# Token block 0 of the gated layers placed ahead of the channel tiles, beside the layer norm

## The chip, the cores and the metric

The kernel runs on all 8 cores of one Trainium2 chip. The batch of 16 sequences is split, two sequences (4096 tokens) to a core; every core runs the same program on its own tokens, with its own copy of the weights, and the cores exchange nothing. The metric is the device time of the slowest core in microseconds. A core has TensorE (PE: matmuls, with PEld for its weight loads), VectorE (DVE), ScalarE (ACT), GpSimd (POOL) and SyncE (SP). SP, ACT and POOL also issue transfers, which all run on the core's 16 DMA engines.

## The reference

```
xn = layernorm(x)                                   # x: [16, 2048, 1024]
x1, x2 = split(xn @ in_proj_w.T + in_proj_b)        # 2048 channels each
u  = silu(causal_conv4(x1) + conv_b)
h_t = dA * h_{t-1} + dB * u_t ;  y_t = sum_n C_n h_t[n]      # 16 states per channel
s  = (y * silu(x2)) @ out_proj_w.T + out_proj_b
g  = silu((silu(xn @ w_gate.T) * (xn @ w_up.T)) @ w_down.T)  # w_*: int32 / 127, hidden 3072
return x + s * g
```

## The kernel before

A core's 4096 tokens are 32 token tiles of 128 (index `q`), 8 pieces of 512 (`p`), or 4 token blocks of 1024 (`nb`). The 2048 channels are 16 channel tiles (`i`); the hidden size 3072 is 24 hidden tiles (`mh`). All work is written out by hand in one program per engine, ordered by semaphores.

1. **Layer norm** (first loop of each engine's program). SP loads x tile by tile, 512 KB in four transfers of 32 partitions each (L349), into 6 slots of `xin`; tile `q` waits until tile `q-6` was normalized. DVE takes the statistics of four tiles (`ln_stats`: two L898, one L901 a tile), ACT makes 1/std of the four (L726, L729), DVE applies it (`ln_apply`, L907, into `xnb`), PE transposes (8 matmuls of 128 columns, L599, into one of two PSUM banks `ps_y`), ACT copies into `xnt` (L733), where all normalized tokens stay. After every four tiles PE runs one piece of `x1` of channel tiles 0 and 1 (8 matmuls of 512 columns each, L498). Before the first tile DVE and ACT compute the table of decay powers (`pr`, 3 MB, L880 and L720) in one piece, which SP writes to DRAM.
2. **First conv**: the causal conv of channel tile 0 as matmuls with diagonal weights (L539, L545), 8 pieces, each taken out by ACT (L699).
3. **Channel tiles**: for each of 16 tiles 8 steps of a Toeplitz product, a chunk scan and outputs, with conv, `x1` of tile `i+2` and `x2` of tile `i` as filler matmuls between (`fillers`). In the last two tiles the fillers are the gate and up matmuls of `mh` 0 to 3 of block 0.
4. **Gated blocks**: for each of 4 token blocks, 24 hidden tiles of gate and up (`gated`, L509: per hidden tile four groups of 8 matmuls, gate and up for two pieces of 512 tokens). ACT takes gate with SiLU into `gat` (L694), DVE multiplies up by it into `hid` (L861). Then `down`: 16 groups of 24 matmuls (L643).
5. **Output projection** and the final combination (L662, L976 to L982), 32 token tiles.

The matmul results of 1, 3, 4 go through two PSUM banks `ps_g` in turn: a group of 8 matmuls waits until the group two before it was taken out by ACT (gate, x1, x2, down) or DVE (up). Weights of 256 KB ("slabs", int32 or float32 in DRAM, cast by the transfer) come by POOL into 4 slots; slab `w+4` is issued when the last matmul of slab `w` is done (L443, L452). `wd`, the down weights, are 24 more such loads, issued once, when the last channel tile's output has been written (L457 to L460); they and `hid` lie in memory that the channel tiles used before.

Of the kernel before, what the change touches and what calls it, by code (L numbers as in the profile page):

```python
# [38 lines left out]
NE = 24  # L39
NXO = 7  # L40
# [19 lines left out]
def gated_rest(nb):  # L60

    return range(4 if nb == 0 else 0, NH)


def gemm_order():

    for p in range(NP):
        yield ("x1", 0, p)
        yield ("x1", 1, p)
# [6 lines left out]
    for nb in range(NB):  # L76
# [13 lines left out]
def ring_order():  # L90
# [3 lines left out]
    for k in range(2):  # L94
        yield ("wt", 0, k)
    for k in range(8):
        yield ("conv", 0, k)
    for k in range(2):
        yield ("s", 0, k)
# [15 lines left out]
def slab_order():  # L115

    yield ("x1", 0)
# [8 lines left out]
    for nb in range(NB):  # L126
# [5 lines left out]
def build_nc():  # L132
# [19 lines left out]
    g_dr = nc.dram_tensor("g_dr", [NQ, 128, 1024], BF16, kind="Internal")  # L152
    x_rows = x.rearrange("b (k t) d -> t (b k) d", t=L)
    out_rows = out.rearrange("b (k t) d -> t (b k) d", t=L)

    with ExitStack() as es:
# [22 lines left out]
        ea = ExitStack()  # L179
        x1h = sbuf(ea, "x1h", [128, 2 * BPC * XH], BF16)  # L180
        w_sb = sbuf(ea, "w_sb", [128, 2 * 2048], BF16)
        wt = sbuf(ea, "wt", [128, 2048], BF16)
        e_sb = sbuf(ea, "e_sb", [128, 2 * 16 * NE], F32)
        f_sb = sbuf(ea, "f_sb", [128, 256], F32)
        h_sb = sbuf(ea, "h_sb", [128, 2 * 1028], BF16)
        d0 = sbuf(ea, "d0", [128, 1024], F32)
        diag = sbuf(ea, "diag", [128, 2 * 512], BF16)

        ep = ExitStack()
        parm = sbuf(ep, "parm_sb", [128, sum(n for _, n in PARM)], F32)  # L190
        xin = sbuf(ep, "xin", [128, 6 * 1024], F32)
        xnb = sbuf(ep, "xnb", [128, 4 * 1024], BF16)
# [36 lines left out]
        x_in = [sem("x_in%d" % k) for k in range(6)]  # L229
# [110 lines left out]
        def sync_program(e):  # L340
            e.dma_start(out=parm[:], in_=parm_dr[:, :]).then_inc(parm_in, 16)
            e.dma_start(out=pack[:], in_=pack_dr[:, :]).then_inc(pack_in, 16)
            e.dma_start(out=pbf[:], in_=pbf_dr[:, :]).then_inc(pack_in, 16)

            def load_x(q):
                if q >= 6:
                    e.wait_ge(xn_done, q - 5)
                for r in range(4):
                    e.dma_start(out=xin[32 * r:32 * r + 32, 1024 * (q % 6):1024 * (q % 6 + 1)],  # L349
                                in_=x_rows[4 * q + r]).then_inc(x_in[q % 6], 16)  # L350

# [13 lines left out]

            load_e(0)
            load_e(1)
            for q in range(12, NQ):
                load_x(q)
# [40 lines left out]

            for q in range(3):
# [27 lines left out]
        def gpsimd_program(e):  # L439
# [14 lines left out]
            first = slab_no["gate", 0, 9]  # L454
            for w in range(first + 4):
                load_slab(w)
            e.wait_ge(xg_out, 16 * NI)  # L457
            for k in range(NH):
                e.dma_start(out=wd[:, 1024 * k:1024 * (k + 1)], in_=wdt[k]).then_inc(wd_in, 16)
# [9 lines left out]
        def tensor_program(e):  # L469
# [124 lines left out]
            e.wait_ge(pack_in, 32)  # L594
            for q in range(NQ):
# [6 lines left out]
                if q % 4 == 3:  # L602
                    in_proj(("x1", 0, q // 4))
                    in_proj(("x1", 1, q // 4))
            w_transpose(0, 0)
            w_transpose(0, 1)
            toeplitz(0, 0)
            for k in range(8):
                conv(0, k)
            states(0, 0)  # L610
# [20 lines left out]
            for nb in range(NB):  # L631
# [4 lines left out]
                if nb == 0:  # L636
                    e.wait_ge(wd_in, 16 * NH)
                e.wait_ge(dve_evac, taken["up", nb, NH - 1, 1])
                for tt in range(8):
                    for half in range(2):  # L640
                        ps = bank_free(("f2", nb, tt, half))
                        for k in range(NH):
# [411 lines left out]
```

## Time and profile before

| | |
|---|---|
| median of 3 runs shown | 2216.53 us (2105.18 to 2348.07) |
| the profiled execution, device time | 2105.83 us |
| its span, first to last instruction, slowest core | 2104.3 us (cores 2095.2 to 2104.3) |
| PE busy | 2010.1 us, 96% |
| DVE, ACT, POOL busy | 924.5, 576.8, 139.6 us |
| chain that ended last | PE 93%, DMA 2%, DVE 2%, ACT 1% |

The profile is of one execution, of the slowest core. Busy time is an engine's time in instructions; matmuls are pipelined and their ends modelled, so that neighbouring ones overlap in the rows. "Waits" name what released an engine; the chain of waits follows the work that ended last back to its start. The granted clock is 1.00 at 2.4 GHz and 0.50 at 1.2 GHz.

### The profile page before, as it was taken

How to read it: one execution, taken by the hardware profiler on the slowest of the kernel's cores; microseconds unless marked ns; L12 is line 12 of the kernel's file. 1: busy time of each engine (PE TensorE's matmuls, PEld its weight loads, DVE VectorE, ACT ScalarE, POOL GpSimd, SP SyncE). 2: the span in 40 equal slices, each digit the busy share in tenths (PEclk: the TensorE clock that was granted, in tenths of full speed). 3: DMA queues.
4: the chain of work that ended last, by engine and by line, in shares of the span. 5: the costliest groups of instructions: out<-in, count | busy, mean ns of one | idle time of the engine just before them, and what ended most of it. 6: DMA issues, size and time to landing. Idle time of an engine off the chain costs nothing.

```text
span 2104.3 us, 41235 instructions; the slowest of 8 cores (2095.2 to 2104.3 us)
## 1 busy us (share of the span) xinstructions
PE 2010.1 (96%) x16512; PEld 988.4 (47%) x16512; DVE 924.5 (44%) x816; ACT 576.8 (27%) x855; POOL 139.6 (7%) x268
## 2 busy tenths in 40 slices
PE   2579999999999999999999999999999999999998
PEld 1345555555555555444444444444444444444443
DVE  6756777777777777732101221012200222016665
ACT  3344444444444444322111121112211121100000
POOL 0000000000000000013100110012100111000000
PEclk8789999999999999999999999999999999999999
DMA  9620111111111112269702553057740554338993
GB/s 215 152 64 16 46 45 36 39 41 36 36 40 36 55 36 51 52 125 153 111 26 50 78 76 58 26 82 113 103 96 26 76 76 70 80 99 242 278 272 110
DMA packets 92427, 180.08 MB, mean 86 GB/s; under 512 B 12754, under 2 KB 39634, under 8 KB 90066
## 3 DMA queue, kind: packets, MB, share of 16 engines
q0 software_dynamic: 38016, 69.22, 22.9%
q1 hardware_dynamic: 38868, 83.04, 14.5%
q10 hardware_dynamic: 15360, 25.18, 3.5%
q8 instruction: 139, 2.28, 0.5%
q14 instruction: 44, 0.36, 0.1%
HBM read 201.51 MB, written 45.09 MB: 117 GB/s over the span
## 4 chain that ended last, share of the span: by engine, by line
PE 93%; DMA 2%; DVE 2%; ACT 1%; issue 1%; SPq 0%; DVEq 0%; ACTq 0%; POOLq 0%
PE ps_g L509 31%; PE ps_g L498 21%; PE ps_g L643 16%; PE ps_y L545 5%; PE ps_g L662 5%; PE ps_y L662 5%; PE ps_y L590 2%; PE ps_y L583 2%; PE ps_t L525 2%; PE ps_y L539 2%; DMA xin<-x 1%; PE ps_y L554 1%; ACT xnt L733 1%; DMA wsl<-wgr 1%; DVE bst L898 0%
## 5 line engine op out<-in xcount | busy, mean ns | idle before, releaser
L509 PE MATMUL ps_g<-xnt,wsl 128*128 128x512 bf16 x3072 | 665.9, 379 | 4.2 <-DVE hid L861 2.3
L498 PE MATMUL ps_g<-xnt,wsl 128*128 128x512 bf16 x2048 | 487.1, 385 | 10.7 <-ACT xnt L733 10.1
L861 DVE SCALAR_TENSOR_TENSOR hid<-ps_g,pack_sb,gat 128x512 bf16<-128x512 f32 x192 | 144.1, 751 | 754.4 <-PE ps_g L509 754.3
L509 PEld LDWEIGHTS ps_g<-xnt,wsl 128*128 128x128 bf16 x3072 | 299.7, 98 | 365.0 <-issue 6.3
L831 DVE TENSOR_TENSOR tsb<-ps_t,pbf_sb 128x2048 bf16<-128x2048 f32 x128 | 293.1, 2290 | 194.6 <-PE ps_t L525 193.1
L643 PE MATMUL ps_g<-wd,hid 128*128 128x512 bf16 x1536 | 332.2, 379 | 4.9 <-DVE hid L861 4.9
L498 PEld LDWEIGHTS ps_g<-xnt,wsl 128*128 128x128 bf16 x2048 | 191.3, 99 | 221.3 <-issue 32.7
L694 ACT ACTIVATE gat<-ps_g,pack_sb 128x512 bf16<-128x512 f32 x192 | 132.0, 687 | 510.2 <-PE ps_g L509 510.2
L643 PEld LDWEIGHTS ps_g<-wd,hid 128*128 128x128 bf16 x1536 | 150.0, 98 | 187.0 <-issue 6.7
L545 PEld LDWEIGHTS ps_y<-diag,x1h 128*128 128x128 bf16 x2048 | 126.0, 98 | 22.3 <-issue 0.3
L545 PE MATMUL ps_y<-diag,x1h 128*128 128x128 bf16 x2048 | 136.1, 220 | 0.0
L683 ACT ACTIVATE sx<-ps_g,pack_sb 128x512 bf16<-128x512 f32 x128 | 88.0, 687 | 163.2 <-PE ps_g L498 163.2
L678 ACT ACTIVATE x1h<-ps_g,pack_sb 128x512 bf16<-128x512 f32 x128 | 87.9, 687 | 161.7 <-PE ps_g L498 161.7
L768 ACT ACTIVATE gst<-ps_g,pack_sb 128x512 bf16<-128x512 f32 x64 | 44.0, 687 | 306.9 <-PE ps_g L643 306.9
L699 ACT ACTIVATE u_sb<-ps_y 128x512 bf16<-128x512 f32 x128 | 76.3, 597 | 91.6 <-PE ps_y L545 91.4
L452 POOL DMA_DIRECT2D wsl<-wgr x96 | 50.6, 528 | 585.9 <-PE ps_g L509 526.8
L599 PE MATMUL ps_y<-pbf_sb,xnb 128*128 128x128 bf16 x256 | 26.1, 272 | 63.4 <-DVE xnb L907 57.4
L662 PE MATMUL ps_g<-xnt 128*128 128x512 bf16 x384 | 84.8, 379 | 0.0
L662 PE MATMUL ps_y<-xnt 128*128 128x512 bf16 x384 | 84.8, 379 | 0.0
L711 ACT ACTIVATE y_sb<-ps_y 128x512 bf16<-128x512 f32 x128 | 76.5, 597 | 12.6 <-PE ps_y L590 11.5
L812 DVE TENSOR_TENSOR vm<-f_sb,e_sb 128x2048 bf16<-128x2048 f32 x32 | 72.9, 2282 | 3.2 <-ACT xnt L733 3.2
L976 DVE TENSOR_TENSOR eac<-ps_y,bob 128x512 f32<-128x512 f32 x32 | 22.1, 692 | 118.5 <-PE ps_y L662 118.5
(66 smaller groups left out, 1101.4 us busy)
## 6 DMA issues: line engine op xcount, KB each, us to landing
wsl<-wgr POOLq DMA_DIRECT2D x96, 256.0 KB, 4.5
wsl<-wur POOLq DMA_DIRECT2D x96, 256.0 KB, 4.5
xin<-x SPq DMA_DIRECT2D x128, 128.0 KB, 4.6
xg_dr<-yt SPq DMA_DIRECT2D x16, 1024.0 KB, 4.0
xnt<-xg_dr SPq DMA_DIRECT2D x12, 1024.0 KB, 13.6
hid<-x SPq DMA_DIRECT2D x68, 128.0 KB, 4.4
out<-hid ACTq DMA_DIRECT2D x68, 128.0 KB, 4.5
wsl<-winr POOLq DMA_DIRECT2D x32, 256.0 KB, 4.3
```

The costliest lines, as they stand in the source:

```text
L498: ins = e.matmul(ps[:, :], w[:, 128 * k:128 * (k + 1)], xnt[:, TOK * k + 512 * p:TOK * k + 512 * (p + 1)], start=(k == 0), stop=(k == NK - 1))
L509: ins = e.matmul(ps[:, :], w[:, 128 * k:128 * (k + 1)], xnt[:, lo:lo + 512], start=(k == 0), stop=(k == NK - 1))
L545: ins = e.matmul(ps[:, 128 * c:128 * (c + 1)], x1_of(i)[:, lo:lo + 128], diag[:, dg:dg + 128], start=False, stop=(tap == 3), skip_group_ch ...
L643: ins = e.matmul(ps[:, :], hid[:, 1024 * k + 128 * tt:1024 * k + 128 * (tt + 1)], wd[:, 1024 * k + 512 * half:1024 * k + 512 * (half + 1)] ...
L662: ins = e.matmul(e_bank(n)[:, :], xgc(s, k)[:, 128 * r:128 * (r + 1)], wout(k)[:, 512 * half:512 * (half + 1)], start=(k == 0), stop=(k == ...
L678: e.activation(to, ps.rearrange("p (t b c) -> p b c t", t=16, b=BPC), AF.Identity, bias=packed["b1s"][:, i:i + 1]).then_inc(act_evac, 1)
L683: e.activation(sx2[:, 512 * p:512 * (p + 1)], ps, AF.Silu, bias=packed["b1s"][:, NI + i:NI + i + 1]).then_inc(act_evac, 1)
L694: e.activation(gat[:, lo:lo + 512], ps, AF.Silu, scale=cns[:, 2:3]).then_inc(act_evac, 1)
L699: e.activation(to, bank(("conv", i, k)).rearrange("p (c d) -> p d c", c=4), AF.Silu).then_inc(ring_act, 1)
L711: e.activation(to, bank(("y", i, st)).rearrange("p (s t) -> p t s", s=4), AF.Identity).then_inc(ring_act, 1)
L831: e.tensor_tensor(to, ps_t[:, :].rearrange("p (k t) -> p k t", t=L), by, ALU.mult).then_inc(tev_done, 1)
L861: e.scalar_tensor_tensor(hid[:, 1024 * mh + 512 * p:1024 * mh + 512 * (p + 1)], ps_g[no[key] % 2][:, :], cns[:, 2:3], gat[:, lo:lo + 512], ...
```

## The change

- Block 0 of the gated layers runs first. PE transposes token tiles 0 to 3, runs gate and up of `mh` 0 and 1 on the first 512 tokens, transposes tiles 4 to 7, runs the same on the second 512, and goes on with `mh` 2 to 23. In `mh` 2 to 13 the transposes of two more token tiles (8 to 31) stand between gate and up. Then come `x1` of channel tile 0, `down` of block 0, the first conv with `x1` of tile 1 between its pieces, and the channel tiles. The last two channel tiles take their fillers from block 1.
- x comes in one transfer per token tile (128 partitions, rows in another order, which the copy into `xnt` undoes), into 8 slots. The first four tiles are issued ahead of the constants; the parameters of the decay table come after tile 7.
- The decay table is made in 8 pieces on DVE and 4 on ACT, which also writes it to DRAM. It, `xin` and `xnb` lie where `hid` and `wd` lie later, hence two waits (`PRK`).
- `wd` is loaded twice: for block 0, and again, as before, after the channel tiles. The first loads of x for the final combination wait until `down` of block 1.

```diff
-            for q in range(6):
-                load_x(q)
+                if q >= 8:
+                    e.wait_ge(xn_done, q - 7)
+                e.dma_start(out=xin[:, 1024 * (q % 8):1024 * (q % 8 + 1)],
+                            in_=x_steps[:, 4 * q:4 * q + 4, :]).then_inc(x_in[q % 8], 16)
...
+            for w in range(12):
+                load_slab(w)
+            for k in range(4):
+                load_wd(k)
+                load_slab(12 + k)
+            for w in range(16, 30):
+                load_slab(w)
+            e.wait_ge(xn_done, NQ)
+            e.wait_ge(ring_done, use["xn", NQ - 1] + 1)
+            for k in range(4, 20):
+                load_wd(k)
+                load_slab(26 + k)
...
+            for key in first_gated():
+                what, nb, mh, p = key
+                if mh == 0 and what == "gate":
+                    for q in range(4 * p, 4 * p + 4):
+                        xn_transpose(q)
+                    e.wait_ge(ring_act, 4 * p + 4)
+                if mh >= 2 and mh < 14 and what == "up" and p == 0:
+                    xn_transpose(2 * mh + 4)
+                    xn_transpose(2 * mh + 5)
+                gated(key)
+            for p in range(NP):
+                in_proj(("x1", 0, p))
+            e.wait_ge(wd_in, 16 * NH)
+            e.wait_ge(dve_evac, taken["up", 0, NH - 1, 1])
+            for tt in range(8):
+                for half in range(2):
+                    down(0, tt, half)
             for k in range(8):
                 conv(0, k)
+                if k == 5:
+                    w_transpose(0, 0)
+                    w_transpose(0, 1)
+                in_proj(("x1", 1, k))
+            toeplitz(0, 0)
...
-                if n == 8 and p == 0:
-                    e.wait_ge(xg_out, 16 * NI)
+                if n == PRK and p == 0:
+                    e.wait_ge(e_out, 64)
```

PE, the start of its program, before: `xnb` is a normalized token tile, `xnt` the transposed ones, `wsl` a weight slab; 32 transposes of four tiles, then two `x1` groups.

```order
L599 MATMUL ps_y<-pbf_sb,xnb 128x128 x32
L498 MATMUL ps_g<-xnt,wsl 128x512 x16
L599 MATMUL ps_y<-pbf_sb,xnb 128x128 x32
L498 MATMUL ps_g<-xnt,wsl 128x512 x16
L599 MATMUL ps_y<-pbf_sb,xnb 128x128 x32
```

The same place in the change, to the first pair of token tiles inside `mh` 3:

```order
L653 MATMUL ps_y<-pbf_sb,xnb 128x128 x32
L564 MATMUL ps_g<-xnt,wsl 128x512 x32
L653 MATMUL ps_y<-pbf_sb,xnb 128x128 x32
L564 MATMUL ps_g<-xnt,wsl 128x512 x48
L653 MATMUL ps_y<-pbf_sb,xnb 128x128 x16
L564 MATMUL ps_g<-xnt,wsl 128x512 x32
L653 MATMUL ps_y<-pbf_sb,xnb 128x128 x16
```

From `mh` 2 on, 16 transposes stand behind every 32 matmuls of gate and up, where 16 matmuls stood behind 32 transposes.

DVE in one hidden tile of the change (`mh` 4): `bst` and `mv` are statistics of a tile of x, `hid` the product of gate and up, `pr` an eighth of the decay table.

```order
L1008 BN_STATS bst<-xin 128x6 x2
L1011 BN_AGGR mv<-bst 128x2
L1008 BN_STATS bst<-xin 128x6 x2
L1011 BN_AGGR mv<-bst 128x2
L972 SCALAR_TENSOR_TENSOR hid<-ps_g,pack_sb,gat 128x512
L1017 TENSOR_SCALAR xnb<-xin,mv,rst 128x1024
L972 SCALAR_TENSOR_TENSOR hid<-ps_g,pack_sb,gat 128x512
L1017 TENSOR_SCALAR xnb<-xin,mv,rst 128x1024
L988 TENSOR_TENSOR pr<-dta,pack_sb 128x768
```

The two `hid` rows, which free PE's banks, stand behind the statistics of two tiles that have to have landed; before, no `hid` row stood among the layer norm's.

ACT in `mh` 4 and the start of `mh` 5 of the change: `gat` is the SiLU of gate, `lnv` and `rst` the 1/std of four tiles (Ln and Exp), `pr` a quarter of the decay table (Exp).

```order
L769 ACTIVATE gat<-ps_g,pack_sb 128x512 x2
L801 ACTIVATE xnt<-ps_y 128x8x128 x2
L793 ACTIVATE lnv<-mv,pack_sb 128x4
L796 ACTIVATE rst<-lnv,pack_sb 128x4
L808 ACTIVATE pr<-pr 128x1536
L810 DMA e_dr<-pr 128x1536
L769 ACTIVATE gat<-ps_g,pack_sb 128x512 x2
L801 ACTIVATE xnt<-ps_y 128x8x128 x2
```

Before, all Ln and Exp of the program stood ahead of the first SiLU; now they stand between SiLUs in `mh` 2, 4, 6, 8 and 10 and before them.

## Rows read from the trace of the kernel before

**Rows 1.** Page, part 2: busy tenths of PE in 40 slices of the span
```profile
PE   2579999999999999999999999999999999999998
```
**Rows 2.** Stages: length; busy PE, PEld, DVE, ACT, POOL; clock, DMA share, GB/s
```profile
0.00:26.20 26.20, 0.00 (x1) 0.03 (x1) 18.23 (x27) 8.64 (x8) 2.46 (x8) 1.00 0.94 226
26.20:139.20 113.00, 65.68 (x408) 36.30 (x408) 76.43 (x125) 46.27 (x63) 1.06 (x2) 0.77 0.63 144
139.20:153.50 14.30, 10.40 (x213) 8.78 (x210) 3.90 (x3) 7.39 (x11) 0.00 (x0) 0.99 0.23 37
```
**Rows 3.** What PE waited for up to 153.5 us: total, times, longest
```profile
PE ps_y L599 <- DVE xnb L907: 57.4, 8, 26.2
PE ps_g L498 <- ACT xnt L733: 10.1, 8, 1.3
```
**Rows 4.** Chain of waits in order of time: start, us, blocks 1 and 2
```profile
1126.55 165.77 PE ps_g L509 x768
1293.66 83.04 PE ps_g L643 x384
1376.70 165.77 PE ps_g L509 x768
```
**Rows 5.** Timeline of the first four token tiles: start, us, engine, instruction
```profile
24.14 0.21 DVE L901 BATCH_NORM_AGGREGATE mv<-bst 128x2 f32<-128x12 f32 x1
25.24 2.98 DVE L907 TENSOR_SCALAR xnb<-xin,mv,rst 128x1024 bf16<-128x1024 f32 x4 [0.89 <-ACT rst L729]
31.77 3.61 PE L498 MATMUL ps_g<-xnt,wsl 128*128 128x512 bf16 x16 [1.26 <-ACT xnt L733]
```
**Rows 6.** Groups of DVE instructions by shape: busy us, mean ns | idle before
```profile
L861 DVE SCALAR_TENSOR_TENSOR hid<-ps_g,pack_sb,gat 128x512 bf16<-128x512 f32 x192 | 144.1, 751 | 754.4 <-PE ps_g L509 754.3
L898 DVE BATCH_NORM_STATS2 bst<-xin 128x6 f32<-128x512 f32 x64 | 40.8, 680 | 16.2 <-DMA xin<-x 15.9 <-DVE cbm L891 0.2
L901 DVE BATCH_NORM_AGGREGATE mv<-bst 128x2 f32<-128x12 f32 x32 | 6.7, 209 | 3.3
L907 DVE TENSOR_SCALAR xnb<-xin,mv,rst 128x1024 bf16<-128x1024 f32 x32 | 23.9, 809 | 13.2 <-ACT rst L729 13.2
L880 DVE TENSOR_TENSOR pr<-dta,pack_sb 128x6144 f32<-128x6144 f32 x1 | 6.6, 6559 | 1.9 <-DMA pbf_sb<-pbf 1.9
```
**Rows 7.** Groups of ACT instructions by shape, and its second table load (timeline)
```profile
L694 ACT ACTIVATE gat<-ps_g,pack_sb 128x512 bf16<-128x512 f32 x192 | 132.0, 687 | 510.2 <-PE ps_g L509 510.2
L733 ACT ACTIVATE xnt<-ps_y 128x1024 bf16<-128x1024 bf16 x32 | 31.2, 1022 | 24.4 <-PE ps_y L599 24.2
L720 ACT ACTIVATE pr<-pr 128x6144 f32<-128x6144 f32 x1 | 5.3, 5323 | 7.7 <-DVE pr L880 7.7
...
138.71 1.93 ACT L703 ACTIVATE wt<-ps_y 128x1024 bf16<-128x1024 bf16 x2
141.64 1.28 ACT L699 ACT_TABLE_LOAD   x1 [1.00 <-PE ps_y L545]
```
**Rows 8.** Timeline of PE in the first conv
```profile
147.00 0.38 PE L539 MATMUL ps_y<-cb,pbf_sb 128*128 128x512 bf16 x1
148.11 0.38 PE L539 MATMUL ps_y<-cb,pbf_sb 128*128 128x512 bf16 x1
153.48 0.59 PE L539 MATMUL ps_y<-cb,pbf_sb 128*128 128x512 bf16 x1 [1.01 <-DVE h_sb L840]
```
**Rows 9.** DMA issues from 0 to 26 us: count, KB each, median us to landing
```profile
xin<-x SPq DMA_DIRECT2D x24, 128.0 KB, 9.7
e_dr<-pr SPq DMA_DIRECT2D x1, 3072.0 KB, 16.6
wsl<-winr POOLq DMA_DIRECT2D x4, 256.0 KB, 11.9
```
**Rows 10.** A stage with two 256 KB weight loads every 3.45 us, columns as in 2
```profile
938.00:1020.00 82.00, 81.50 (x378) 36.91 (x379) 16.52 (x22) 16.51 (x24) 24.48 (x47) 1.00 1.05 157
```
**Rows 11.** Chain of waits, timeline of SP and PE: slabs beside loads of x
```profile
926.82 11.43 DMA wsl<-wgr
...
925.14 7.65 SPq L404 DMA_DIRECT2D xo<-x  x12
...
938.50 6.85 PE L509 MATMUL ps_g<-xnt,wsl 128*128 128x512 bf16 x31 [1.86 <-DMA wsl<-wgr]
```

More of the change, by code:

```diff
@@ L39 @@
 NE = 24
+PRK = 12
 NXO = 7
@@ L75, in gemm_order @@
                     yield at[st, k]
-    for nb in range(NB):
+    for nb in range(1, NB):
         for mh in gated_rest(nb):
@@ L115, in slab_order @@
 def slab_order():
+    for mh in range(NH):
+        yield ("gate", 0, mh)
+        yield ("up", 0, mh)
     yield ("x1", 0)
@@ L125, in slab_order @@
                 yield name
-    for nb in range(NB):
+    for nb in range(1, NB):
         for mh in gated_rest(nb):
@@ L629, in tensor_program @@
                     outputs(i, st)
-            for nb in range(NB):
+            for nb in range(1, NB):
                 for mh in gated_rest(nb):
@@ L640, in tensor_program @@
                     for half in range(2):
-                        ps = bank_free(("f2", nb, tt, half))
-                        for k in range(NH):
-                            ins = e.matmul(ps[:, :], hid[:, 1024 * k + 128 * tt:1024 * k + 128 * (tt + 1)],
-                                           wd[:, 1024 * k + 512 * half:1024 * k + 512 * (half + 1)],
-                                           start=(k == 0), stop=(k == NH - 1))
-                        ins.then_inc(gemm_done, 1)
+                        down(nb, tt, half)
             e.wait_ge(wo_in, 16 * NI)
@@ new lines, in scalar_program @@
+            e.wait_ge(pack_in, 32)
+            rstd(0)
+            for q in range(4):
+                xn_evac(q)
+            rstd(1)
+            e.wait_ge(parm_in, 16)
+            e.activation(tmp1[:], par["al1"], AF.Exp).then_inc(exp_done, 1)
+            e.activation(ed1[:], par["ld1"], AF.Exp).then_inc(exp_done, 1)
+            for mh in range(2):
+                gate_evac(("gate", 0, mh, 0))
+            for q in range(4, 8):
+                xn_evac(q)
+            rstd(2)
+            for mh in range(2):
+                gate_evac(("gate", 0, mh, 1))
@@ L740, in scalar_program @@
+            for p in range(NP):
+                in_proj(("x1", 0, p))
+            for tt in range(8):
+                for half in range(2):
+                    down_evac(0, tt, half)
             for k in range(8):
                 u_evac(0, k)
+                if k == 5:
+                    wt_evac(0, 0)
+                    wt_evac(0, 1)
+                in_proj(("x1", 1, k))
             for i in range(NI):
@@ L755, in scalar_program @@
                     y_evac(i, st)
-            for nb in range(NB):
+            for nb in range(1, NB):
                 for mh in gated_rest(nb):
@@ new lines, in vector_program @@
+            for q in range(4):
+                ln_stats(q)
+            for q in range(4):
+                ln_apply(q)
+            for q in range(4, 8):
+                ln_stats(q)
+            for q in range(4, 8):
+                ln_apply(q)
+            ln_stats(8)
+            ln_stats(9)
+            hid_evac(("up", 0, 0, 0))
+            make_dta()
+            ln_stats(10)
+            hid_evac(("up", 0, 1, 0))
+            ln_stats(11)
+            make_pr(0)
+            ln_stats(12)
```

325 lines of the change are left out of this document (192 added, 133 removed).

## Prediction

> **What bounds the kernel now.** First the page's busy tenths [rows 1]: PE is full from the fourth slice (53 us each) to the end and far from it in the first three. The stages say how much [rows 2]: nothing until 26.2 us, then 113 us with 65.7 busy at a granted clock of 0.77, so mostly at the lower of its two levels. The waits name the releaser [rows 3]: the transposes waited 57.4 us for DVE's normalized tiles, 26.2 of it before the first. The chain of waits from block 1 on is PE without a hole [rows 4]: 165.77 us of gate and up (768 matmuls, 0.2158 us each), then 83.04 of `down`. So PE's work sets everything behind the head, and only the head has time to give. I count to one mark that both kernels have, the first conv matmul of channel tile 1, now at 153.48 us [rows 8]. What lies behind it stays, but for one block, which moves ahead of it: 250.0 us, the distance from block 1's start to block 2's [rows 4]. The change gains if its head, with block 0 in it, reaches the mark before 153.5 + 250.0 = 403.5 us.
>
> **The change, step by step (us from the start of the span).**
>
> *First tiles.* In the first 26 us the DMA engines are 94% busy at 226 GB/s [rows 2]. Four tiles of x (2.1 MB), the constants (0.2) and four slabs (1.05) are 3.3 MB, 15 us at that rate, after some 3 us until bytes flow: landed at 18. Before, parameters came first and DVE made the whole decay table (6.56 us, [rows 6]) ahead of the statistics; this is gone from the front. Statistics of the last tile take 1.5 (two of 0.68, one of 0.21, [rows 6]), ACT's table load 1.3 [rows 7], 1/std 0.9 (24.35 to 25.24, [rows 5]): `ln_apply` starts at 21.7 instead of 25.24. PE began its first full matmul 6.5 us behind that [rows 5]: 28.2.
>
> *Up to `mh` 2.* PE has few things it may do here, since DVE must first go through tiles 4 to 7. DVE: apply 0 to 3 until 24.7 (2.98, [rows 5]), statistics 4 to 7 until 30.7, 1/std, apply until 34.6, statistics 8 and 9 until 37.6, and only then the first `hid` (0.75) until 38.4. PE's fourth group needs that bank: 38.4 to 40.2. Tiles 4 to 7 are transposed next, 5.6 as for 0 to 3, until 45.8. Four more groups take 6.9, and ACT's 1/std of tiles 8 to 11 stands ahead of their first gate with two table loads, which adds about 0.4. `mh` 2 starts at 53.1. Some of the 8 groups run at the lower level, twice as long (13.8 more if all did and nothing hid it, 0 if none); most of that lies beside DVE's chain. I take 2: 55.
>
> *`mh` 2 to 13.* PE needs 32 x 0.2158 = 6.9 and 16 transposes. A conv piece of one 512-column and sixteen 128-column matmuls takes 1.11 [rows 8], so 16 transposes take 0.9: 7.8 for one `mh`. DVE's work beside it: two `hid` 1.5, two statistics 3.0, two applies 1.5 (back to back 0.745 each, [rows 5]), an eighth of the table 0.8 [rows 6]: 6.8, so it fits, by 1.0. ACT in an even `mh`: two gates 1.4, two copies 2.0, 1/std 0.7, a quarter of the table 1.4, two table loads 2.6 [rows 7]; 8.1 in that one and 3.4 in the next. Followed instruction by instruction, the gate behind the second load leaves its bank 0.2 us before PE wants it. Twelve of 7.8 are 93.6. What is open is DMA. In `mh` 3 to 10 (62 us) 16 tiles of x, 16 slabs, 4 loads of `wd` and three quarters of the table move. At 1.74 us for a slab (82 us / 47, [rows 10]), 2.3 for a tile and 10.4 for the table (bytes at 226 GB/s), they need 82 us, 20 too many. At the read rate of rows 10 (0.52 MB in 1.74 us) a tile takes 1.74 as well, the table 7.8, and they need 70, 8 too many, which the lookahead absorbs (a tile is asked for two `mh` ahead less 5.4 us of DVE work, 10.2; a slab three slabs ahead, 10.4). So 0 to 20. I take 4, near the lower end, as the stage of rows 10 kept the DMA engines just as full (1.05) and PE lost nothing in it.
>
> At about 300 GB/s a core this demand is under the share of 358 that the Trainium skill gives a core when both of a pair stream (HBM Reference, Specifications); by that page alone the stall would be 0 and the sum 4 less. No row here reaches 358 over a stage.
>
> End of `mh` 13: 55 + 93.6 + 4 = 152.6.
>
> *`mh` 14 to 23, `x1`, `down`.* 10 x 6.9 = 69.1, 221.7. One slab and one `wd` load per two groups, as in rows 10, where PE lost nothing. `x1` of tile 0 is 64 matmuls, 13.8, 235.5. In it the last `hid` leaves, so `down` waits 0 instead of the 1.3 a block pays today (1293.66 - 1126.55 - 165.77, [rows 4]); 83.0: 318.5.
>
> *First conv with `x1` of tile 1.* Eight pairs of 1.11 [rows 8] and 1.73, and two transposes of W, 0.9: 23.6, 342.1. DVE makes W, V and d0 beside it, under 10 of 23 us. Toeplitz 0, its evacuation (2.3) and the first scan (1.2) stand in line here, where the conv hid the evacuation: 3.8. The mark comes at 345.9.
>
> *Behind the mark.* 2104.3 - 153.5 = 1950.8, less 250.0, is 1700.8. One stall of 1.86 may go: a slab took 11.43 us to land beside 12 loads of x [rows 11], and these loads now come later (0 to 1.9; I take 1.9). End of the span: 345.9 + 1698.9 = 2044.8; the device time of the profiled run is 1.5 above its span: 2046.3, say **2046**, against 2105.8. Of the three runs shown, 2105.18 is like the profiled one; the median, 2216.53, lies 5% higher for no reason that the profile shows, and the forecast is for executions like the profiled one.
>
> **The rivals.**
>
> (a) *DMA sets the pace of `mh` 3 to 10.* DVE stops in the statistics of a tile that has not landed, and both `hid` rows stand behind them. For it: in the first 26 us x took 9.7 and slabs 11.9 to land [rows 9], and 11.43 in rows 11 did stop PE. Against it: today's head idles its DMA (0.63, [rows 2]). With the 20 of the upper end: 2062; with another 10 of late landings 2072.
>
> (b) *A switch of tables costs more than its load.* Behind ACT's last copy, which ended at 140.64, 1.00 us passed before the second load began [rows 7]; the profile puts it down to a matmul. If it belongs to the switch, an even `mh` holds the gate 2.0 - 0.2 = 1.8 too long, five times, and the start three switches: 12 more, 2058. The Trainium skill says that a switch costs some 2.66 us, half of it draining (ScalarE: Activation LUTs, What ACT_TABLE_LOAD costs), and to batch by set, which this change undoes. By that figure it would be an estimated 2.6 late five times, 4 at the start, and about 2063.
>
> (c) *The start chain is longer*: a constant or tile 7 lands late and every step behind it moves. x in one transfer of 128 partitions has no row here. If tile 3 lands at 26, the end of the busy stage of today [rows 2], DVE starts 8 later and PE meets half clock throughout (8 more): 2062.
>
> (d) *Slower than before.* A tile of x is requested when the tile eight earlier is applied, and its statistics stand two `mh` later, less about 5.4 us of DVE work. If landing takes L, one `mh` takes (L + 5.4) / 2 as soon as this is above 7.8, that is, L above 10.2. Equal to before it is at 7.8 + 60 / 12 = 12.8, so L = 20; 2% slower, 102 us, at 16.3, L = 27. The longest landing of the head is 16.6, that of 3 MB [rows 9], which makes 11.0 and 2046 - 4 + 38 = 2080. For it speaks that slabs, x and table writes meet on the same engines; against it that no half-megabyte row comes near 20.
>
> That the change does nothing is no rival: 77 us of PE's idle head and the low clock are in rows 2, and the block's matmuls need nothing that lands later than tile 7.
>
> **How the numbers follow.** Forecast 0.64; (a) 0.15; (b) 0.09; (c) 0.08; (d) 0.04. About 2% is what a measurement of this kernel can tell from no change: 2063.7 and 2147.9. Forecast and (b) lie under 2063.7, and most of (c) and half of (a): 0.80 faster. The rest of (a) and (c), and most of (d), 0.18, are within; 0.02 slower. The range begins where both allowances (2 and 4) are gone and the first tiles land 6 sooner, 2034, and reaches into (a), 2070; (d) and the far end of (a) are left out, about 0.15 with what is below.
>
> **What would show it.** PE's first full matmul at 28, `mh` 2 at 55, the first `x1` at 222, the mark at 346. A clock near 1.00 from 55 on. DVE's waits for x beyond tile 16 in sum under 4 us: more is (a), and landings above 20 are (d). PE waiting for ACT's gate in `mh` 3, 5, 7, 9, 11 is (b). `down` of block 0 without a wait. What would make it wrong most easily is the start, a chain of a dozen steps through four engines, and the unknown landing time of x beside slabs.

## Result, and the profile after

The changed kernel takes 2057.84 us (median of four runs, 2055.95 at best), the kernel before 2160.86 in the same session (2105.01 at best). Two of before's four runs, and one of the change's, were disturbed; the comparison leaves them out and gives a ratio of **0.9772** (95% interval 0.9748 to 0.9795): 2.3% or 48 us faster. The forecast was 2046, a gain of 60. The direction and the way were right, and the time lies in the range; 12 us of the gain did not come. Most of what follows is on these 12.

In the profiled execution the span is 2056.4 us on the slowest core (2046.5 to 2056.4, mean 2050.9). Read against the forecast's own marks:

| stretch | forecast | after, eight cores | mean |
|---|---|---|---|
| PE's first full matmul at | 28.2 | 28.4 to 29.3 | 28.8 |
| `mh` 2 starts at | 55 | 52.5 to 55.7 | 54.6 |
| `mh` 2 to 13 takes | 97.6 (93.6 + 4) | 98.8 to 103.2 | 101.0 |
| `mh` 14 to 23 takes | 69.1 | 69.6 to 70.8 | 70.1 |
| `x1`, `down`, first conv, to the mark | 124.2 | 125.5 | 125.5 |
| behind the mark | 1698.9 | 1697.6 to 1703.2 | 1699.8 |
| end of the span | 2044.8 | 2046.5 to 2056.4 | 2050.9 |

The marks are the starts of the first weight load of each stage in each core's timeline. The mean core is 6.1 us late: 3.4 of it in `mh` 2 to 13, and 1.0, 1.3 and 0.9 in the three stretches behind, less 0.4 at the start. The slowest core is another 5.5 behind the mean one; the sum, made for one core, had no term for that.

The page's busy tenths of PE, its clock and the DMA share in 40 slices: three thin slices at the front in [rows 1] have become one, and the DMA engines are busy through the first four (a slice is 51 us).

```profile
PE   4999999999999999999999999999999999999998
...
PEclk9999999999999999999999999999999999999999
DMA  7989400011111111111133992177631554248994
```

The stages of core 0 (the slowest), columns as in [rows 2]: length; busy PE, PEld, DVE, ACT, POOL; clock, DMA share, GB/s.

```profile
0.00:28.00 28.00, 3.79 (x32) 3.17 (x32) 13.15 (x22) 4.88 (x7) 2.46 (x8) 1.00 0.92 231
28.00:56.00 28.00, 21.82 (x96) 9.57 (x99) 17.96 (x34) 13.15 (x18) 1.59 (x3) 0.88 0.56 145
56.00:88.00 32.00, 31.50 (x191) 16.12 (x193) 26.47 (x46) 20.91 (x27) 6.67 (x12) 1.00 0.98 205
88.00:104.00 16.00, 12.18 (x61) 5.56 (x61) 10.17 (x17) 7.52 (x9) 1.58 (x3) 0.89 1.03 222
104.00:128.00 24.00, 22.66 (x138) 11.48 (x140) 17.95 (x31) 14.16 (x19) 3.22 (x6) 1.00 1.02 264
128.00:152.00 24.00, 23.82 (x145) 12.29 (x146) 11.28 (x18) 14.46 (x18) 3.17 (x6) 1.00 0.70 118
```

Where the layer norm held PE at 65.7 busy of 113 us and a clock of 0.77 [rows 2], PE is now nearly full at 1.00. But from 56 to 128 us the DMA engines are busy at a share of 0.98 to 1.03, and in 88 to 104 PE loses 3.8 of 16 us and some clock. What PE waited for there (50 to 160 us, cores 0 and 3: total, times, longest):

```profile
PE ps_g L564 <- DMA wsl<-wur: 2.9, 1, 2.9
PE ps_g L564 <- DMA wsl<-wgr: 0.9, 2, 0.7
PE ps_g L564 <- ACT gat L769: 0.8, 1, 0.8
PE ps_g L564 <- DVE hid L972: 0.4, 1, 0.4
...
PE ps_g L564 <- DMA wsl<-wgr: 4.1, 3, 2.9
PE ps_g L564 <- DMA wsl<-wur: 4.0, 2, 3.4
```

These are slabs: every one of the eight cores waited 2.6 to 8.1 us for them here. DVE, in the same stretch, waited 3.2 to 6.4 us for x (6.4 on core 0). The DMA issues of 56 to 128 us (count, KB each, median us to landing) stand against [rows 9]:

```profile
xin<-x SPq DMA_DIRECT2D x14, 512.0 KB, 10.5
wsl<-wur POOLq DMA_DIRECT2D x9, 256.0 KB, 8.9
e_dr<-pr ACTq DMA_DIRECT2D x3, 768.0 KB, 10.6
wsl<-wgr POOLq DMA_DIRECT2D x8, 256.0 KB, 9.1
wd<-wdt POOLq DMA_DIRECT2D x4, 256.0 KB, 15.8
```

A slab was asked for about 10.4 us ahead by the prediction's count, and the median landing takes 9 of them; the slabs that PE waited for took much longer, as the experiments show. The timeline of core 0 at the worst place shows the late slab, the late x beside it, ACT's 1/std late in turn, and PE's matmuls behind the gap at 0.30 us each (8 in 2.43), where they take 0.2158 at full clock:

```profile
94.88 2.43 PE L564 MATMUL ps_g<-xnt,wsl 128*128 128x512 bf16 x8 [2.88 <-DMA wsl<-wur]
95.71 1.28 DVE L1008 BATCH_NORM_STATS2 bst<-xin 128x6 f32<-128x512 f32 x2 [3.42 <-DMA xin<-x]
...
97.39 1.28 ACT L793 ACT_TABLE_LOAD   x1 [3.61 <-DVE mv L1011]
```

The 8.0 us by which core 0 exceeds 93.6 in `mh` 2 to 13 are then 5.0 of waits (3.8 slabs, 0.8 ACT, 0.4 DVE), 1.8 of clock (16 us at 0.89) and 1.2 that no wait shows.

### The profile page after: what moved, and what is told of

It reads as the page before. It is cut to its first block, busy times and chain, and to the rows that moved or that the text cites. A ratio compares the mean times of both kernels' runs of the same rounds, so it can differ in the third digit from the quotient of the medians.

```text
span 2056.4 us, 40950 instructions; the slowest of 8 cores (2046.5 to 2056.4 us)
## 1 busy us (share of the span) xinstructions
PE 1982.2 (96%) x16264; PEld 983.8 (48%) x16512; DVE 923.4 (45%) x823; ACT 590.5 (29%) x870; POOL 154.0 (7%) x292
## 3 DMA queue, kind: packets, MB, share of 16 engines
q0 software_dynamic: 41472, 75.52, 25.4%
## 4 chain that ended last, share of the span: by engine, by line
PE 93%; DMA 3%; issue 2%; ACT 1%; DVE 1%; SPq 0%; DVEq 0%; ACTq 0%; POOLq 0%
PE ps_g L564 31%; PE ps_g L553 21%; PE ps_g L660 16%; PE ps_y L600 6%; PE ps_g L737 5%; PE ps_y L737 5%; PE ps_y L645 2%; PE ps_y L638 2%; PE ps_t L580 2%; PE ps_y L594 2%; DMA xin<-x 1%; PE ps_y L609 1%; DMA wsl<-wur 1%; DMA wsl<-wgr 1%; DVE bst L1008 0%
## 5 line engine op out<-in xcount | busy, mean ns | idle before, releaser
L564 PE MATMUL ps_g<-xnt,wsl 128*128 128x512 bf16 x3001 | 673.2, 383 | 18.4 <-DMA wsl<-wur 2.9
L553 PE MATMUL ps_g<-xnt,wsl 128*128 128x512 bf16 x1923 | 451.9, 380 | 13.9 <-issue 6.2
L972 DVE SCALAR_TENSOR_TENSOR hid<-ps_g,pack_sb,gat 128x512 bf16<-128x512 f32 x184 | 138.1, 751 | 618.8 <-PE ps_g L564 618.7
L660 PE MATMUL ps_g<-wd,hid 128*128 128x512 bf16 x1442 | 319.1, 379 | 3.9 <-DVE hid L972 2.4
L660 PEld LDWEIGHTS ps_g<-wd,hid 128*128 128x128 bf16 x1472 | 143.9, 98 | 176.5 <-issue 3.3
L912 DVE TENSOR_TENSOR w_sb<-e_sb 128x2048 bf16<-128x2048 f32 x16 | 36.5, 2283 | 95.5 <-PE ps_g L660 95.5
L490 POOL DMA_DIRECT2D wsl<-wur x96 | 50.8, 529 | 344.9 <-PE ps_g L564 251.8
```

Of the source, the lines that this page charges most:

```text
L490: e.dma_start(out=slab(w), in_=src).then_inc(slab_in[w % 4], 16)
L553: ins = e.matmul(ps[:, :], w[:, 128 * k:128 * (k + 1)], xnt[:, TOK * k + 512 * p:TOK * k + 512 * (p + 1)], start=(k == 0), stop=(k == NK - 1))
L564: ins = e.matmul(ps[:, :], w[:, 128 * k:128 * (k + 1)], xnt[:, lo:lo + 512], start=(k == 0), stop=(k == NK - 1))
L660: ins = e.matmul(ps[:, :], hid_of(nb, k)[:, 128 * tt:128 * (tt + 1)], wd[:, 1024 * k + 512 * half:1024 * k + 512 * (half + 1)], start=(k = ...
L972: e.scalar_tensor_tensor(hid_of(nb, mh)[:, 512 * p:512 * (p + 1)], ps_g[no[key] % 2][:, :], cns[:, 2:3], gat[:, lo:lo + 512], ALU.mult, AL ...
```

## Experiments

The labels are used below as names. All ratios are to the kernel before on the same chip. Where a cause is read from a stretch, it is the mean of the eight cores of the profiled execution.

**The changed kernel again** (`after_copy`), as a yardstick for the rest.

> The changed kernel itself, as the yardstick for the others of this chip. 2054 to 2060 us; mh 2 to the end of mh 13 takes 99 to 103 us on all cores (it is 12 x 7.8 = 93.6 where nothing stalls).

2056.66 us, ratio 0.9769 (0.9755 to 0.9782); `mh` 2 to 13 takes 98.7 to 102.5, mean 100.3. So the stretch repeats.

**Is the gain the overlap?** `e1_seq` keeps block 0 in front and takes the layer norm out of it again:

```diff
-                    for q in range(4 * p, 4 * p + 4):
+                    for q in range(4 * p, 4 if p == 0 else NQ):
                         xn_transpose(q)
...
-                if mh >= 2 and mh < 14 and what == "up" and p == 0:
-                    xn_transpose(2 * mh + 4)
-                    xn_transpose(2 * mh + 5)
```

(with the statistics, 1/std and copies of tiles 8 to 31 moved alike on DVE and ACT).

> The changed kernel, but the whole layer norm of tiles 8 to 31 stands ahead of the second half of mh 0: block 0 is still moved to the front, and its matmuls no longer lie beside the layer norm. Theory (the gain is the matmuls that fill the holes and the low clock of the layer norm): DVE needs 24 x 2.3 = 54 us and waits for 1/std six times, about 62, so mh 2 starts near 107 instead of 53 to 56; behind it mh 2 to 13 takes 83 to 90, so mh 14 begins some 30 to 40 us later and the time is 2085 to 2100, most of the gain lost. Rival (the gain comes from the front: x first, no table, no parameters): stays under 2065.

2099.29 us, ratio 0.997 (0.9958 to 0.9983). `mh` 2 starts at 112.7 (107 expected), `mh` 2 to 13 takes 85.7. Between, core 6, columns as above:

```profile
26.00:54.00 28.00, 16.75 (x110) 9.62 (x107) 21.38 (x42) 15.74 (x22) 0.00 (x0) 0.81 0.68 194
54.00:112.00 58.00, 26.52 (x186) 18.90 (x187) 41.08 (x76) 25.02 (x35) 1.06 (x2) 0.53 0.45 127
```

For 58 us PE does transposes at a clock of 0.53, which is half speed nearly throughout. Without the overlap 42.6 of the 49 us are gone; the move with the new front is worth the other 6.5.

**Is it the front?** `e2_start` and `e2b_start` put only the new front into the kernel before:

```diff
-            e.dma_start(out=parm[:], in_=parm_dr[:, :]).then_inc(parm_in, 16)
-            e.dma_start(out=pack[:], in_=pack_dr[:, :]).then_inc(pack_in, 16)
...
-            for q in range(6):
+            for q in range(4):
                 load_x(q)
+            e.dma_start(out=pack[:], in_=pack_dr[:, :]).then_inc(pack_in, 16)
...
+                if b == 3:
+                    e.wait_ge(pr_done, 1)
+                    e.activation(pr[:], pr[:], AF.Exp).then_inc(e_done, 1)
```

> The kernel before with only the front of the change: x first, parameters and decay table later, made between the layer norm's tiles. Channel tiles and blocks stay where they were. Theory (the gain is block 0 beside the layer norm): the first tiles come some 4 us sooner, the table's 6.6 us of DVE work only moves, so 0 to 5 us are won: 2100 to 2106. Rival (the gain comes from the front alone): 2060 to 2075.

2129.1 us, ratio 1.0111 (1.0093 to 1.0129): slower, which neither the theory nor the rival expected. The waits of SP and DVE (core 7, up to 180 us) name the flaw of the experiment: SP stood 26.4 us before the write of the decay table, with x behind it in its queue.

```profile
SPq L359 <- ACT pr L743: 26.4, 1, 26.4
...
DVE bst L885 <- DMA xin<-x: 44.7, 10, 27.2
```

> As e2_start, with its flaw mended: ACT writes the decay table, so that SP's queue goes on loading x (in e2_start SP waited 26 us for the table with 14 tiles of x behind it). Theory (the front alone gains nothing to speak of, the table's DVE work only moves between the tiles): 2100 to 2112. Rival (the front is where the gain is): 2060 to 2080.

With ACT writing the table: 2111.05 us, ratio 1.0028 (1.0018 to 1.0038). The front alone wins nothing and loses 0.3%, near the upper end of what was expected: PE starts 0.8 us sooner (first wait 25.4 against 26.2, core 5 against [rows 3]), but the table's work then stands between the tiles that PE waits for (60.7 in sum against 57.4). That the front does better in the change, where PE has block 0 to do meanwhile, is argued and not shown: no run has the change without it.

**Are the DMA engines what holds `mh` 2 to 13?** Three runs change the DMA load of `mh` 3 to 10. `e3_wd_late` moves four `wd` loads from `mh` 4 and 5 to `mh` 11 and 12 (so it changes POOL's order too):

```diff
-            for w in range(12):
+            for w in range(26):
                 load_slab(w)
             for k in range(4):
                 load_wd(k)
-                load_slab(12 + k)
-            for w in range(16, 30):
-                load_slab(w)
+                load_slab(26 + k)
```

> The changed kernel, but the first four wd loads go out with slabs 26 to 29 (mh 11 and 12, when the last x is on its way) instead of with slabs 12 to 15 (mh 4 and 5). Theory (the DMA engines are full in mh 3 to 10 and slabs land late): 4 x 1.7 = 7 us of DMA work leave the full stretch, so mh 2 to 13 shrinks by 3 to 7 us, to 94 to 99, and the whole by as much, 2050 to 2054. Rival (ACT's table loads hold the gate): 99 to 103 as before. Rival (DVE waits for x since its transfer is slow by its layout, however free the engines): unchanged within 1 us.

`e5_half_x` halves x from tile 8 on:

```diff
+                n = 1024 if q < 8 else 512
-                e.dma_start(out=xin[:, 1024 * (q % 8):1024 * (q % 8 + 1)],
+                e.dma_start(out=xin[:, 1024 * (q % 8):1024 * (q % 8) + n],
...
```

> The changed kernel, but tiles 8 to 31 of x load only half of their columns (the rest is what the slot held before; the output is another). 24 x 0.9 = 22 us less DMA work, 15 of it in mh 3 to 10. Theory (full DMA engines): mh 2 to 13 falls to 94 to 96, as in e3_wd_late. Rival (slabs are late by the order of POOL's queue, in which wd stands ahead of them): 98 to 103, as in the changed kernel.

`e9_table_twice` adds 3 MB of writes, issued by ACT right behind the first ones:

```diff
                 e.dma_start(out=e_dr[:, lo:lo + 1536], in_=pr[:, lo:lo + 1536]).then_inc(e_out, 16)
+                e.dma_start(out=e2_dr[:, lo:lo + 1536], in_=pr[:, lo:lo + 1536]).then_inc(e_out, 16)
...
```

> The changed kernel, with each quarter of the decay table written to DRAM twice, the second time to a place that nobody reads: 3 MB more DMA in mh 4 to 10, nothing else. Theory (the DMA engines are the limit in that stretch): 3 MB are 8 to 10 us of all sixteen engines (7.8 at 0.52 MB in 1.74 us for two slab loads' bytes, or three quarters to all of 10.4 at 226 GB/s), so mh 2 to 13 grows from 99 to 103 to 106 to 113, and the whole to 2063 to 2070. Rival (late slabs have another cause, as the order of POOL's queue or the casts): 99 to 104, whole unchanged.

The prediction's own demand for `mh` 3 to 10, at 1.74 us for each 256 KB load and each tile and 7.8 for the table, is 20 x 1.74 + 16 x 1.74 + 7.8 = 70.4 us of 62 there are. Against it, the measured stretch (the change's stretch is that of its first profile, its whole time that of `after_copy`):

| run | DMA demand, of 62 us | `mh` 2 to 13, mean (range) | whole |
|---|---|---|---|
| `e5_half_x` | 56.5 (16 half tiles less) | 95.0 (94.5 to 95.4) | 2049.97, one run |
| `e3_wd_late` | 63.4 (four loads less) | 95.0 (94.4 to 96.6) | 2051.26, ratio 0.9745 (0.9731 to 0.9758) |
| the change | 70.4 | 101.0 (98.8 to 103.2) | 2056.66, ratio 0.9769 |
| `e9_table_twice` | 78.2 (three more quarters) | 107.3 (106.3 to 109.9) | 2061.88, one run (2063 to 2070 expected) |

Up to 63 of 62 the stretch is flat at 95.0; the next 7.0 us of demand cost PE 6.0. That is what a full resource looks like, and neither POOL's order nor the table loads changed in `e5_half_x`, where the loss goes all the same. `e9_table_twice` is less clean. Of its 6.3 us over the change, 3.0 are longer waits for slabs (7.4 in sum against 4.4, mean of the eight cores), but 2.4 are longer waits for ACT's gate (2.9 against 0.5), because ACT issues the second write ahead of that gate (on core 5 the table load for the gate of `mh` 5 starts at 84.46, behind that issue from 83.64 to 84.32). Whether the sixteen engines or the memory behind them is what is full, no run separates. PE's waits of 50 to 165 us show both. First `e3_wd_late` (core 7), where no slab appears any more, then `e9_table_twice` (core 5):

```profile
PE ps_g L562 <- ACT gat L767: 1.6, 3, 0.7
PE ps_g L562 <- DVE hid L970: 0.7, 1, 0.7
```

```profile
PE ps_g L565 <- DMA wsl<-wgr: 5.5, 1, 5.5
PE ps_g L565 <- DMA wsl<-wur: 3.1, 2, 1.9
PE ps_g L565 <- ACT gat L770: 2.9, 4, 1.1
PE ps_g L565 <- DVE hid L974: 2.3, 2, 1.2
```

The Trainium skill says that transfers issued by different engines run on the same sixteen and interleave (DMA: Bandwidth & Descriptors, Issuing engines are not separate DMA queues). The runs agree: writes that ACT issued in `e9_table_twice` made the slabs late that POOL issued (waits of 7.4 us against 4.4).

Where the stall falls, the average over 62 us does not tell. From the transposes of one `mh` to those of the next it takes 13.2 us from `mh` 6 to 7 and 8.7 from 7 to 8, and 7.8 to 8.1 elsewhere (mean of the eight cores), so 6.3 of the 7.4 us above 93.6 fall there. PE waits there for the slabs that POOL asks for between and just behind the four `wd` loads. The DMA issues of 80 to 92 us of the change, core 0:

```profile
wsl<-wur POOLq DMA_DIRECT2D x2, 256.0 KB, 15.4
wd<-wdt POOLq DMA_DIRECT2D x2, 256.0 KB, 18.0
wsl<-wgr POOLq DMA_DIRECT2D x2, 256.0 KB, 17.0
```

These four slabs took 14.5 to 17.1 us to land; the six asked for from 56 to 76 us took 6.7 to 9.9. The first of them was asked for at 80.15 and wanted by PE at 92.00 (the row at 94.88 less its wait), 11.9 us later. The slabs of the same place took 8.9 to 9.6 in `e3_wd_late` (core 7) and 8.8 to 12.0 in `e5_half_x` (core 4, same order as the change), both about within that time. So the excess came as a burst beside the `wd` loads and not evenly: by the prediction's prices, an estimate, `mh` 3 to 6 demand 37.4 us of 31 and `mh` 7 to 10 33.0. Whether spacing the four loads out would do as well as moving them was not tried.

**Is it the form of the x transfers?** `e6_four` returns to four transfers of 32 partitions and before's order of rows:

```diff
-                e.dma_start(out=xin[:, 1024 * (q % 8):1024 * (q % 8 + 1)],
-                            in_=x_steps[:, 4 * q:4 * q + 4, :]).then_inc(x_in[q % 8], 16)
+                for r in range(4):
+                    e.dma_start(out=xin[32 * r:32 * r + 32, 1024 * (q % 8):1024 * (q % 8 + 1)],
+                                in_=x_rows[4 * q + r]).then_inc(x_in[q % 8], 16)
...
```

> The changed kernel, with x in four transfers of 32 partitions per tile and before's order of rows, as before the change. Theory (bytes count, not the layout): mh 2 to 13 stays within 98 to 104 us, PE's first full matmul within 28 to 30. Rival (one transfer of 128 partitions is the slow form): 94 to 97, first matmul up to 4 us sooner. The other way (32 partitions are slower): mh 2 to 13 some 5 longer.

2060.59 us, one run. First full matmul at 30.6 (29.8 to 31.2) instead of 28.8 (28.4 to 29.3): the single transfer is the better form there, by 1.8 us. `mh` 2 to 13 takes 103.1 (99.6 to 107.9) instead of 101.0 (98.8 to 103.2); these ranges overlap. What makes the difference (four times the issues, or the smaller transfers) was not taken apart.

**The small stalls, one by one.** `best` is `e3_wd_late` with three reorderings:

```diff
             for k in range(20, NH):
+                load_slab(26 + k)
                 load_wd(k)
...
+            hid_evac(("up", 0, 0, 0))
             ln_stats(8)
             ln_stats(9)
-            hid_evac(("up", 0, 0, 0))
...
             for k in range(8):
+                if k == 7:
+                    toeplitz(0, 0)
                 conv(0, k)
...
-            toeplitz(0, 0)
```

> The changed kernel with the four wd loads as in e3_wd_late, slabs 46 to 49 issued ahead of wd 20 to 23, the first hid ahead of the statistics of tiles 8 and 9, and the first Toeplitz product ahead of the last conv piece of channel tile 0. Theory: 3 to 7 us from the first, 1.2 from the second (the stall of slab 46), up to 2.3 from the third (mh 2 starts that much sooner), 2 from the fourth (the wait for its evacuation): 2046 to 2052 us. Rival (these waits are replaced by the next ones in line): no better than e3_wd_late.

2043.28 us, ratio **0.9701** (0.9688 to 0.9715), 13 us under the change and 3 under the lower end of what was expected. Each part answers in its own stretch: `mh` 2 starts at 51.5 instead of 54.6, `mh` 2 to 13 takes 94.8, `mh` 14 to 23 takes 69.1 on all cores, and `x1` to the mark 123.8 instead of 125.5. The spans of the cores lie within 3.1 us (2036.9 to 2040.0) instead of 9.9, so the slowest gains more than the mean. All that PE waited for from 50 to 165 us (core 7):

```profile
PE ps_g L563 <- ACT gat L769: 0.6, 2, 0.4
PE ps_g L563 <- DMA wsl<-wgr: 0.4, 1, 0.4
```

**Do the table switches cost anything?** `e4_best_no_switch` is `best` without Ln and Exp behind the first SiLU:

```diff
-                e.activation(lnv[:, 4 * b:4 * b + 4], mvv[:, 4 * b:4 * b + 4, 1], AF.Ln,
+                e.activation(lnv[:, 4 * b:4 * b + 4], mvv[:, 4 * b:4 * b + 4, 1], AF.Ln if b < 2 else AF.Identity,
...
-                e.activation(pr[:, lo:lo + 1536], pr[:, lo:lo + 1536], AF.Exp).then_inc(e_done, 1)
+                e.activation(pr[:, lo:lo + 1536], pr[:, lo:lo + 1536], AF.Identity).then_inc(e_done, 1)
...
```

> The version called best, but 1/std of tiles 8 to 31 and the decay table are made with Identity in place of Ln and Exp, so that ACT loads no table between its first SiLU and the end of block 0's gate and up (the values of the normalization and of the decays are then others; every instruction keeps its size). Theory (a switch costs its 1.28 us load, which ACT has to spare): mh 2 to 13 stays at 94 to 95.5, at most 1 us shorter, mh 2 starts up to 2 us sooner, the whole 2040 to 2043. Rival (a switch holds the gate some 2 us five times, and the start): 2030 to 2035. For rival (b) of the prediction, which would have put the whole shortfall of the changed kernel on these switches, mh 2 to 13 would have to drop by what best still has above 93.6, and the changed kernel's 99 to 103 would not have dropped in e3_wd_late at all.

Ratio 0.97 (0.9679 to 0.9721), the same as `best`; `mh` 2 at 51.8, `mh` 2 to 13 at 96.0, 1.2 longer and not shorter (94 to 95.5 expected). Twelve loads less gain nothing in sum, but they are not free. From the transposes of `mh` 5, 7, 9 and 11 to the next ones `best` takes 8.0 on the mean core, as the change does where no slab is late, and `e4_best_no_switch` 7.8 to 7.9: 0.2 us, four times. What it wins there it loses in other hidden tiles, to waits for DVE's `hid` (1.4, mean of the eight cores) and for slabs (0.8); why these came up was not pursued. The timeline of the change, core 0, shows why the price is small, and bears on [rows 7]: 1/std and its load fill a gap of ACT. The second load starts only when the gate that needs it is done, so it does take that gate out 1.28 us later, but PE is then at work on the other bank for 1.7 (8 x 0.2158) and on transposes for 0.9.

```profile
60.04 1.93 ACT L801 ACTIVATE xnt<-ps_y 128x1024 bf16<-128x1024 bf16 x2
61.98 1.28 ACT L793 ACT_TABLE_LOAD   x1
...
65.87 1.28 ACT L769 ACT_TABLE_LOAD   x1 [1.29 <-PE ps_g L564]
67.17 1.27 ACT L769 ACTIVATE gat<-ps_g,pack_sb 128x512 bf16<-128x512 f32 x2
...
81.92 1.28 ACT L769 ACT_TABLE_LOAD   x1 [0.61 <-PE ps_g L564]
83.21 1.27 ACT L769 ACTIVATE gat<-ps_g,pack_sb 128x512 bf16<-128x512 f32 x2
...
84.05 7.07 PE L564 MATMUL ps_g<-xnt,wsl 128*128 128x512 bf16 x31
```

The last three rows are `mh` 5, where a quarter of the decay table also stood ahead of the load. The first gate is out at 83.90 (83.21 + 0.69, [rows 7]), and PE goes on at 84.05, 0.2 later than in a hidden tile without a switch.

No time passes ahead of the first load (60.04 + 1.93 = 61.97), which fits that the 1.00 of [rows 7] was the wait that the profile named. The Trainium skill's 2.66 us for a switch (ScalarE: Activation LUTs, What ACT_TABLE_LOAD costs) does not appear in these rows; 1.28 does.

**Do the first slabs hold up x?** `e8_slabs_later` is `best` with

```diff
+            e.wait_ge(x_in[1], 16)
+            load_slab(0)
+            load_slab(1)
+            e.wait_ge(x_in[3], 16)
-            for w in range(26):
+            for w in range(2, 26):
                 load_slab(w)
```

> The version called best, but POOL asks for slabs 0 and 1 only when tile 1 of x has landed, and for slabs 2 and 3 when tile 3 has. Theory (in the first 20 us the transfers share full DMA engines, so x waits for slabs): four slabs of 1.7 us less ahead of tile 3, its statistics start at 14 to 16.5 instead of 18.8, PE's first full matmul comes at 25 to 27 instead of 28.2 to 29.5, mh 2 some 2 to 4 us sooner, the whole 2039 to 2042. Rival (x lands at its own pace, slabs or not, or the slabs now come too late for the first matmul): 2043 to 2047.

The first full matmul comes at 22.4 instead of 28.8, sooner than was expected: the four slabs did hold x. But `mh` 2 starts only 3.1 sooner (48.4), `mh` 2 to 13 takes 1.0 longer, and the whole is 2042.82 us, ratio 0.9696 (0.9681 to 0.9711), not to be told from `best`, though the profiled spans average 2.6 less. The chain moved to the next link (timeline of core 0): tile 7 lands late behind the other transfers, DVE and ACT do its 1/std, and PE waits for the first gate to be taken out.

```profile
24.83 1.29 DVE L1012 BATCH_NORM_STATS2 bst<-xin 128x6 f32<-128x512 f32 x2 [1.61 <-DMA xin<-x]
...
30.74 0.58 PE L567 MATMUL ps_g<-xnt,wsl 128*128 128x512 bf16 x1 [4.74 <-ACT gat L773]
```

## Why the prediction was right or wrong

*What bounds it.* Right. The time behind the head was set by PE's work, and the head had the time to give: `e1_seq` shows that the overlap is 42.6 of the 49 us. One reading was too strong: a clock of 0.77 [rows 2] is the lower level for about 46% of the stretch ((1 - 0.77) / 0.5), not mostly.

*First tiles.* Right to 0.6 us. `ln_apply` began at 22.49 (21.7 forecast), the first full matmul 6.6 behind it:

```profile
22.49 2.98 DVE L1017 TENSOR_SCALAR xnb<-xin,mv,rst 128x1024 bf16<-128x1024 f32 x4 [2.17 <-ACT rst L796]
...
29.13 1.44 PE L564 MATMUL ps_g<-xnt,wsl 128*128 128x512 bf16 x3 [1.37 <-ACT xnt L801]
```

*Up to `mh` 2.* Right: 54.6 against 55, with the clock at 0.88 in 28 to 56 us. That DVE's statistics of tiles 8 and 9 stood ahead of the first `hid` was named there as the step that holds PE; putting the `hid` first took 3 us off.

*`mh` 2 to 13: the step that failed.* The demand of 70 us in 62 was worked out correctly from its rows; the sentence "8 too many, which the lookahead absorbs" was wrong, and with it the choice of 4 out of 0 to 20. The measured term is 7.4 on the mean core (101.0 - 93.6) and 9.6 on the worst. The lookahead was no shorter than counted: 11.9 at the late slab of core 0 against 10.4, which left out the transposes. But the sum spread the excess evenly, and it came in one place, where slabs beside the four `wd` loads took 14.5 to 17.1 us to land. [rows 10] misled, since there the demand was two slabs in 3.45 us, just what the engines could do, with nothing behind; equal DMA shares of 1.0 do not tell a resource that keeps up from one that falls behind. Of the 7.4, 6.0 go with the four `wd` loads. The other 1.4 stay in `e3_wd_late` and `e5_half_x` alike; some 0.8 of them are the gate behind a table load in `mh` 5, 7, 9 and 11, which leaves its bank 0.2 too late where the prediction had it 0.2 early, and the rest was not taken apart.

*`mh` 14 to 23.* 1.0 short on the mean core. The cause is an order I had read past: `wd` 20 to 23 stand ahead of slab 46 in POOL's queue, and it took 10.86 us to land; with the slabs ahead of these loads all cores take 69.1. The chain of waits of core 0 (its first two rows belong to `mh` 2 to 13):

```profile
80.15 14.49 DMA wsl<-wur
...
101.90 12.79 DMA xin<-x
...
209.83 10.86 DMA wsl<-wgr
```

*To the mark.* 1.3 short. From the first Toeplitz product to the mark it took 4.3 instead of 3.8, and PE waited 2.04 of it for DVE's evacuation; `best` puts the product under the last conv piece and wins 1.7. The remaining 0.8 lie in small waits, 0.5 of them for ACT at the transposes of W.

```profile
348.86 0.40 PE L580 MATMUL ps_t<-vm,w_sb 32*128 32x256 bf16 x8
...
351.93 0.51 PE L580 MATMUL ps_t<-vm,w_sb 32*128 32x256 bf16 x8 [2.04 <-DVE tsb L942]
353.17 0.58 PE L594 MATMUL ps_y<-cb,pbf_sb 128*128 128x512 bf16 x1 [0.72 <-DVE h_sb L951]
```

*Behind the mark.* 1699.8 on the mean core, 0.9 above the forecast (which took 250.0 for a block where [rows 4] give 1376.70 - 1126.55 = 250.15). The stall of [rows 11] is gone as hoped (no wait for a slab behind 360 us on any core). Core 0, the longest here with 1703.2, waits for DVE near the end of the channel tiles, where `hid` stood behind a gating of 2.27 (first row). All eight cores wait there, 2.3 to 2.7 us. What core 0 has beyond most others is a clock of 0.73 and 0.84 in the two stretches of 8 us around it, where six cores keep 1.00, and 1.1 us in the first channel tile (50.0 against 48.9 on core 1), which was not looked into:

```profile
1073.47 2.27 DVE L979 TENSOR_TENSOR yt<-yt,sx 128x4096 bf16<-128x4096 bf16 x1
...
1076.93 3.62 PE L564 MATMUL ps_g<-xnt,wsl 128*128 128x512 bf16 x8 [2.73 <-DVE x1h L972]
```

*The rivals.* (a) was true in kind and a third of its size: PE stopped, DVE's waits for x came to 3.2 to 6.4, on five cores above the 4 that the prediction set as its sign, but 7 us and not 20 were lost. Its path was another: PE waited 4.4 us directly for slabs and 0.2 for the `hid` behind DVE's waits (mean of the eight cores). (b) is refuted in its size by `e4_best_no_switch`: a switch held PE 0.2 us in four hidden tiles, not 1.8 in five. (c) did not occur (first full matmul at 28.8). (d): `mh` 2 to 13 averaged 8.4 us a hidden tile, far from the 12.8 at which the change would have won nothing.

## What to carry to other kernels

Work that needs little DMA is a good cover for a phase bound by DVE and DMA, but every load placed into that phase for convenience then counts: add up its DMA demand against its length, piece by piece and not over the whole phase, and where a piece is over 1, take the excess as a stall (here 6.0 us for 7.0) rather than hope for lookahead. Lookahead helps while a load lands within it: here 12 us in hand sufficed for landings up to 12, not for 14 to 17. Move loads that nobody needs yet (four `wd` loads here, 6 us) to the next stretch with room, and issue what PE needs next ahead of what it needs later. Read a null result hidden tile by hidden tile: `e4_best_no_switch` won 0.2 us in four places and lost as much and more in others. Sum for the slowest core and not for the mean one: small stalls differ by core, and taking them away closed the cores of the profiled executions from 9.9 to 3.1 us.

## What the hardware showed that was not expected

A wait inside a dense stage was often followed by more loss than its length. Around the 2.9 us wait for a slab the granted clock of 88 to 104 us was 0.89, an estimated 1.8 us more (0.11 of 16), and behind the 2.73 us wait in the last channel tile 8 matmuls took 3.62 us, 0.45 each, about what the lower clock level gives, against 0.2158 at the upper. Not every wait was: core 3, which waited 7.8 us for slabs in `mh` 6 to 8, kept 1.00 from 84 to 116 us, and core 1 kept 1.00 behind a wait of 2.3 in the last channel tile.

With all sixteen engines busy, the profile's rate depended on the mix: 205 to 264 GB/s in the stretches of the change above, 157 in [rows 10]. Much of that is its way of counting: a weight of 512 KB of int32 in DRAM counts as the 256 KB of bf16 that land. With the weights counted as they are read, an estimate, the same stretches moved 286 to 334 GB/s and [rows 10] 306 (twice 12.2 MB of weights and 0.66 MB of the rest in 82 us). The 358 that the Trainium skill gives a core's share (HBM Reference, Specifications), and by which the stall was to be 0, was not reached in any of these stretches either way, and the stall was there.
